# A third coupling cycle ahead of the last value products, and the logarithm ahead of the receptance's tanh, in an RWKV and coupled-FFN kernel on eight cores

## The edit

On TensorE `layer1(2)` goes ahead of `project_r`, and each later step of the third cycle goes one product ahead. On VectorE the second cycle's update goes ahead of `scan_p`, `weighted_v(5)` ahead of `local_numerator`, and the third cycle's update ahead of `weighted_v(7)` and the making of `y`. On ScalarE the Ln and Exp of the denominator come right behind the second cycle's tanh, and the tanh of the receptance comes behind `gelu1(2)`, with the Gelu table loaded.

```diff
@@ ScalarE
             tanh_logit(1)
-            for m in range(M):
-                act.wait_ge(s_rown, m + 1)
-                S.activation(r_tanh[:, m, :], ps[:, R_PAIR + m, :], ACT.Tanh, scale=0.5).then_inc(s_rt, 1)
 
             S.preload_act_table_set(EXP_LN_SET)
             act.wait_ge(s_den, 1)
...
             S.preload_act_table(ACT.Gelu)
             gelu1(2)
+            for m in range(M):
+                act.wait_ge(s_rown, m + 1)
+                S.activation(r_tanh[:, m, :], ps[:, R_PAIR + m, :], ACT.Tanh, scale=0.5).then_inc(s_rt, 1)
             gelu2(2)
@@ VectorE
             weighted_v(4)
-            scan_p()
             coupling(1)
             turn(1)
             update(1)
+            scan_p()
+            weighted_v(5)
             local_numerator()
-            weighted_v(5)
             prefix_share()
             r_over_den()
             shares()
             weighted_v(6)
+            coupling(2)
+            turn(2)
+            update(2)
             weighted_v(7, (0,))
             merge_p(0)
             prefix_y(0)
             weighted_v(7, (1,))
             merge_p(1)
             prefix_y(1)
-            coupling(2)
-            turn(2)
-            update(2)
@@ TensorE
             project_v(5)
+            layer1(2)
             project_r()
-            layer1(2)
+            layer2(2)
             project_v(6, (0,))
-            layer2(2)
+            layer3(2)
             project_v(6, (1,))
-            layer3(2)
+            logits(2)
             project_v(7, (0,))
-            logits(2)
             project_v(7, (1,))
```

## The computation

```python
# attention branch, xx is xn shifted by one token
k = einsum('btc,dc->btd', xn*mix_k + xx*(1-mix_k), Wk)     # v with mix_v, r with mix_r
# WKV: p, q, o carried over the tokens, per channel
y = (A*p + Bc*v_t) / (A*q + Bc);   p = A2*p + B2*v_t;   q = A2*q + B2
s = einsum('btc,dc->btd', sigmoid(r) * y, Wo)

# coupled branch
out = xn
for _ in range(3):
    h = gelu(out @ w1 + b1); h = gelu(h @ w2 + b2); h = gelu(h @ w3 + b3)
    tf = sigmoid(h @ w4 + b4)
    coupling = 0.1 + adaptive_range * (0.7*gf + 0.3*tf - 0.5) * 2
    out = out + coupling * twist(out)        # twist swaps and signs the quarters
return x + s * silu(out)
```

## The kernel as it stood

| | |
|---|---|
| median of 3 runs | 129.5 us (129.39 to 129.66) |
| profiled execution, its own time | 129.8 us |
| its span (slowest core) | 128.0 us (cores 126.7 to 128.0) |
| PE busy | 108.2 us (85%) |
| VectorE (DVE) busy | 91.3 us (71%) |
| ScalarE (ACT) busy | 75.8 us (59%) |
| granted TensorE clock, mean per core | 0.952 to 0.959 |
| chain of waits over the span | PE 54%, ACT 23%, DVE 9%, issue 6%, DMA 4%, POOL 2% |

### Its profile

How to read it: one execution, slowest core, us unless ns; L and a number is a source line. 1 busy time by engine, 2 the same in 40 slices (tenths; PEclk the granted TensorE clock), 3 DMA queues, 4 the chain that set the end, 5 groups by cost and what they waited for, 6 DMA issues and landing times.

```text
span 128.0 us, 1256 instructions; the slowest of 8 cores (126.7 to 128.0 us)
## 1 busy us (share of the span) xinstructions
PE 108.2 (85%) x332; PEld 53.9 (42%) x332; DVE 91.3 (71%) x208; ACT 75.8 (59%) x138; POOL 40.5 (32%) x75
## 2 busy tenths in 40 slices
PE   2994599999999959987879999995999995999900
PEld 2983245354465535525364444442344441424200
DVE  0247099986369798553958099999999999626991
ACT  0308978889667979797959042996230299216030
POOL 5256659869970799041000600000000000000030
PEclk9999779999999999999975699999999999999998
DMA  2899999500000000000000000000000040000004
GB/s 69 196 269 336 271 267 301 162 0 5 5 0 0 0 0 0 0 0 0 0 0 0 0 0 5 0 0 0 3 0 0 0 164 0 0 0 0 0 0 164
DMA packets 7404, 7.09 MB, mean 55 GB/s; under 512 B 787, under 2 KB 6883, under 8 KB 7398
## 3 DMA queue, kind: packets, MB, share of 16 engines
q1 hardware_dynamic: 7216, 6.98, 18.6%
q10 hardware_dynamic: 182, 0.05, 0.3%
HBM read 6.50 MB, written 0.52 MB: 55 GB/s over the span
## 4 chain that ended last, share of the span: by engine, by line
PE 54%; ACT 23%; DVE 9%; issue 6%; DMA 4%; POOL 2%; SPq 0%; DVEq 0%; ACTq 0%; POOLq 0%
PE ps L998 18%; PE ps L1025 15%; PE ps L985 5%; PE ps L1071 5%; PE ps L1064 4%; DMA x_all<-x 4%; PE ps L1022 2%; ACT weight L517 2%; ACT mixed L618 2%; ACT h L497 2%; ACT x_all L488 2%; DVE prev_v L786 2%; ACT weight L489 2%; ACT xn_stage L477 2%; PE ps L1085 1%
## 5 line engine op out<-in xcount | busy, mean ns | idle before, releaser
L998 PE MATMUL ps<-x_all,w_kvr 128*128 128x512 f32 x64 | 29.4, 599 | 0.0
L1025 PE MATMUL ps<-mixed,w_kvr 128*128 128x512 f32 x56 | 29.0, 643 | 0.0
L998 PEld LDWEIGHTS ps<-x_all,w_kvr 128*128 128x128 f32 x64 | 11.8, 190 | 14.8 <-issue 14.8
L461 POOL TENSOR_TENSOR h<-h,x_all 128x512 f32<-128x512 f32 x1 | 1.3, 1266 | 50.9 <-DVE h L961 50.9
L701 DVE SCALAR_TENSOR_TENSOR mixed<-ps,vecs,weight 128x512 f32<-128x512 f32 x14 | 10.5, 749 | 8.4 <-ACT weight L489 8.3
L1025 PEld LDWEIGHTS ps<-mixed,w_kvr 128*128 128x128 f32 x56 | 11.7, 210 | 10.8 <-issue 8.6
L665 DVE BATCH_NORM_STATS2 stats<-x_all 128x6 f32<-128x256 f32 x32 | 11.3, 414 | 5.6 <-DMA x_all<-x 5.6
L485 ACT ACTIVATE prev_v<-ps,one_minus 128x512 f32<-128x512 f32 x14 | 9.7, 690 | 6.0 <-PE ps L985 5.9
L711 DVE TENSOR_REDUCE neg_o<-ps 128x2 f32<-128x1024 f32 x7 | 8.5, 1216 | 6.3 <-PE ps L1025 6.3
L415 POOL TENSOR_SCALAR xn_stage<-x_all,neg_mean,rstd 128x256 f32<-128x256 f32 x20 | 12.7, 644 | 0.7 <-PE ps L985 0.7
L985 PE MATMUL ps<-ident,xn_stage 128*128 128x128 f32 x64 | 8.6, 276 | 4.9 <-ACT xn_stage L477 4.6
(11 more groups left out here) (141 smaller groups left out, 169.0 us busy)
## 6 DMA issues: line engine op xcount, KB each, us to landing
x_all<-x SPq DMA_DIRECT2D x7, 512.0 KB, 9.7
x_all<-x SPq DMA_DIRECT2D x2, 256.0 KB, 4.3
x_all<-x_own_t SPq DMA_DIRECT2D x1, 512.0 KB, 3.2
out<-h SPq DMA_DIRECT2D x2, 256.0 KB, 2.1
w_c<-cn_w SPq DMA_DIRECT2D x1, 256.0 KB, 7.9
w_kvr<-wk_t SPq DMA_DIRECT2D x1, 256.0 KB, 8.1
w_kvr<-wv_t SPq DMA_DIRECT2D x1, 256.0 KB, 9.1
w_kvr<-wr_t SPq DMA_DIRECT2D x1, 256.0 KB, 4.2
```

The lines of the kernel that those rows point to most:

```text
L998: last = mm(ps[:, pair + m, :], w_kvr[:, w, k, m * P:(m + 1) * P], src[:, k, :], start=(k == 0), stop=(k == M - 1))
L1025: last = mm(ps[:, k_pair(n) + m, :], w_kvr[:, 0, k, columns], mixed[:, ring(n, 0), k, :], start=False, stop=(k == M - 1))
```

## A guess before measuring

TensorE set the time from 95 us; after the change VectorE carries the end: `y` at 119.3, then product halves 2.1 and multiply 0.65, add about 122.2 against 124.09, 1.8 us less: 127.7 us, between 127.1 and 128.7.

## Measured

New time over old: 0.9934, so faster.

| | before | after |
|---|---|---|
| median of 8 runs each | 129.44 us | 128.95 us |
| ratio of the changed kernel to the one before | | 0.9934 (95% interval 0.9905 to 0.9963) |
| profiled execution, its own time | 129.8 us | 128.68 us |
| its span; all cores | 128.0 us; 126.7 to 128.0 | 126.9 us; 123.7 to 126.9 |
| granted clock, mean per core | 0.952 to 0.959 | 0.938 to 0.972 |

The change makes the kernel faster by 0.66% (0.37% to 0.95%), which is 0.85 us of 129.44. The ratio leaves out three runs of the changed kernel in which one die (four of the cores) ran longer at a lower clock (134.1 to 137.8 us); the median holds them. Forecast were 127.7 us and at least 127.1, at most 128.7; by the ratio the time is 128.6, and the median 128.95 is outside.

What follows compares the result with a forecast made beforehand.

Steps and rivals of the forecast that it cites:

- the other side: Products with `w_o`: TensorE idles about 2 us ahead of them; were the clock halved, 130.7 us; slower had chance 0.07.
- the longest stop here, 1.57 us: TensorE's stop ahead of `layer2(2)` before the change, waiting for `gelu1`; claimed to have left the clock at full.
- The price of the fall: Products with `w_o` at halved clock: last half 1.7 us more, first push it back as much again, giving 130.7 us.
- TensorE's gain is spent there: VectorE's end: update costs 3.0 us, `weighted_v(7)` starts at 115.9, its halves with `y` end at 119.3, against 119.55.
- Silu is long finished: After `y`, only two product halves, 2.1 us, and the multiply, 0.65, precede the add, at about 122.2 against 124.09.
- the second tanh is followed by its coupling at once: Second tanh ends at 95.95, `coupling(1)` follows instead of at 98.26; state is there when `layer1(2)` begins at 98.7.
- ScalarE's two table loads, logarithm and exponential: Ln, Exp and both loads run on ScalarE from 96 to 100.7 and wait for nothing; `gelu1(2)` ends at 102.9.
- the 1.57 us stop ahead of the third cycle's second layer: TensorE's stop ahead of `layer2(2)`, waiting for `gelu1` behind the receptance's tanh, Ln, Exp and two table loads, vanishes.
- The last value product: On TensorE, value product 7 ends near 115.7, about 1.8 us earlier.
- the weighted sums of tile 7: On VectorE, `weighted_v(7)` starts at 115.9, after the third tanh at 112.9 and an update of 3.0 us.
- The final add at full clock: The add at the end starts at about 122.2, where it started at 124.09, 1.8 us less.
- the one from the end of `y` to the add: From `y`, ending at 119.3, two product halves, 2.1 us, and the multiply, 0.65, bring the add to about 122.2.

## Review

### Why the prediction was right in its order and wrong in its time

**The main cause.** The change is worth 1.78 us on a core that keeps its clock, and nearly nothing on one that doesn't. From the second layer of the second coupling cycle to the issue of the output, the kernel before took 36.43 us (88.39 to 124.82), the changed one 34.65 us on a core at full clock (87.60 to 122.25) and 36.35 us on a core whose TensorE clock fell to 0.50 (87.42 to 123.77). The clock fell on five of eight cores, ahead of the last products, where TensorE now stops for 2.03 us; the products took 5.37 us instead of 3.67. With one extra, unused product put into that stop the clock held on all cores and the kernel took 127.57 us, ratio 0.9849 to before (0.9791 to 0.9908), against 0.9934 (0.9905 to 0.9963) for the change: with the stop filled the gain is 1.5% instead of 0.7%.

**The step that failed** is the weighing of the other side. The forecast time took the products with `w_o` at full clock. It said that "the longest stop here, 1.57 us, left the clock at full", and so gave the fall, of which it saw the place and the length of the stop ("idles about 2 us"), a small chance; measured, the clock fell there on five of eight cores. But 1.57 us was the longest stop of the second stage on the slowest core, and on another it was longer. On core 5 of the kernel before, the second layer of the second cycle came behind one of 2.38 us and shows the fall at full size:

```profile
86.56 3.60 PE L1071 MATMUL ps<-h,w_c 128*128 128x512 f32 x4 [2.38 <-ACT h L497]
```

There the four records took 3.60 us, on the other seven cores, behind about 1.40 us, 1.98. A stop of 2 us was thus outside what the row of 1.57 us could vouch for, and another core's row of the same trace said so.

**The price of the fall was too high.** The prediction gave 3.0 us (130.7 against 127.7), having counted 1.7 for the last half of the products and "as much again" for the first (these terms would even give 131.1). Measured is 1.70 in all (5.37 - 3.67; VectorE's wait for the first half, 3.16 against 1.46). The 1 us slices of core 4 of the changed kernel show the clock down from about 117.9 to 121.3 us (0.93, 0.50, 0.50, 0.50, 0.86), so it came back before the products ended at 122.4: the price was half of the 3.4 us for which the clock was down, and not in proportion to all eight records.

**VectorE's update, in front of `y`, earned nothing.** The change puts the third update ahead of the making of `y`, and the prediction had it that TensorE's gain is spent there and that the end gains because Silu is long finished. The gain is there at full clock, but this move does not make it, and the order without it was not priced. With the update put back behind `y`, all else as changed, the final add ends 35.17 us after the second layer of the second cycle, against 35.18 with it in front at full clock: the update, some 3.0 us of VectorE work, stands in series with the end either ahead of `y` or ahead of Silu. What differs is TensorE's stop, 0.23 against 2.03 us. So without this part the kernel took 127.97 us (0.9867), and this part alone, on the kernel before, 132.26 us (one run), with a stop of 3.74 us.

**What held, and where 1.78 was luck.** Counted from the second layer of the second cycle, the third cycle's first layer starts after 10.30 us (forecast 10.3), as the second tanh is followed by its coupling at once. ScalarE's two table loads, logarithm and exponential run under products, and the 1.57 us stop ahead of the third cycle's second layer is gone. The last value product ends after 27.58 us (forecast 27.3), the weighted sums of tile 7 start after 27.77 (forecast 27.5), and the stop is 2.03 us (forecast about 2). The final add at full clock starts after 34.18 us (forecast 33.8, before 35.70), so 1.52 us earlier and not the 1.89 that lie between the predicted 122.2 and 124.09. The step that was too short is the one from the end of `y` to the add: it took 3.11 us (31.07 to 34.18), where 2.1 and 0.65 were given, which also add up to 122.05 and not 122.2. The other 0.25 us of the 1.78 come from the final add itself, 1.00 us instead of 1.25, which the prediction did not have: it overlaps GpSimd's add of the other half for 0.45 us instead of 0.71. That 1.78 us meet the forecast 1.8 is in this part luck.

**Why the gain isn't nil.** The time is that of the slowest core, and cores reach the second cycle at different times: 85.95 to 88.02 us in the changed kernel's profile, through work that the change doesn't touch. A part of that spread is another fall of the clock, in the first stage: from 60 to 76 us the mean granted clock was 0.79 on core 6 and 0.89 on the other seven. First core 6, then core 4:

```profile
60.00:76.00 16.00, 14.84 (x34) 7.22 (x33) 10.64 (x25) 10.10 (x23) 2.17 (x1) 0.79 0.00 0
```

```profile
60.00:76.00 16.00, 14.84 (x40) 7.09 (x39) 11.23 (x26) 11.13 (x24) 2.17 (x1) 0.89 0.00 0
```

Read in slices of a quarter of a microsecond, core 6 stood at 0.50 for 6.8 us and the others for 3.4, which by estimate put core 6 back by half of the difference, 1.7 us. Core 6, the latest, kept its clock at the last products and spanned 125.8 us; with that fall too it would by estimate have ended about 1.7 us later, at 127.5. Core 4, earlier by 0.6 us but with the fall, ended last at 126.9. So what an execution gains depends on which cores fall. This is read from one profiled execution of each kernel and not shown for the others; it fits a measured 0.85 us between the 0.08 of a core that falls and the 1.78 of one that doesn't. Of the 1.1 us by which the two profiled spans differ, 0.97 is core 4's earlier arrival (87.42 against 88.39), not the tail.

The Trainium skill, page "TensorE: Matmul & The Clock Gate", Part 1 (The HAM clock gate), states that the half clock is the engine's default and that activity releases it; the runs agree, in that unused products in the stop kept the clock at 1.00 on eight of eight cores. Its section "Loop structure matters more than you think" sets back-to-back products against a wait between them, with an idle time of 8 us as the bad case; here 2.03 us were enough on five of eight cores.

**What stays open:** why three cores kept their clock through 2.03 us and one through 3.74 us in the same execution as others that lost it. No run here separates what these cores did differently. So the length of the stop makes the fall likely here and does not decide it alone.

### What to carry to other kernels

When a reorder takes a stop out of TensorE's stream, look where the next one opens and how long it is, and read the granted clock of every core around stops of that length, not only of the slowest core. Of two orders with equal sums on the path, take the one that leaves TensorE the shorter stop; where none does, a product that nobody reads, in a free PSUM bank and short enough to end before the wait does, kept the clock here. The cores of one execution do not fall together, and the time is that of the slowest, so a profile of that core alone shows one case of several.

### What the runs showed of the hardware

A stop of 2.03 us let TensorE's granted clock fall to 0.50 on 5 of 8 cores, one of 3.74 us on 7 of 8, one of 1.17 us on none. The same shows at another stop, ahead of the second layer of the second cycle: in the six profiled executions it was about 1.40 us on 40 cores, whose next four records took at most 1.99 us on all, and 2.38 to 2.41 us on 8 cores, of which 5 took 3.53 to 3.60 us and 3 kept 1.98 or 1.99.

Which cores have the longer stop there goes with an earlier fall. Between 60 and 76 us the same 40 cores stood at 0.50 for about 3.4 us (33 cores) or 6.8 us (7 cores), and the same 8 cores kept 1.00. So a core that kept its clock reached the wait for the Gelu earlier and stopped 1 us longer. Ahead of that earlier fall TensorE had no stop over 0.47 us from 62 us on (1.37 us at 60.6 on one core); what it did between the full products were three groups of products with one column each, in the network that makes the global gate.

When the fall came differs. In the changed kernel and in the one with the move alone it came about 0.5 to 1.2 us into the products behind the stop on 11 of the 12 cores that fell, and 0.1 us ahead of them on the twelfth (core 4 of the changed kernel: products from 117.03, clock down from about 117.9). At the stop of 2.38 to 2.41 us it came 0.1 to 0.3 us before that stop ended, on all five that fell. Core 5 of the kernel before, whose products start at 86.56:

```profile
86.00:87.00 1.00, 0.44 (x1) 0.44 (x2) 1.00 (x5) 0.51 (x1) 0.00 (x0) 0.71 0.00 0
```

In both cases the work behind the stop pays: 1.70 us on core 4 of the changed kernel and on core 0 of the one with the move alone (5.37 us for eight records instead of 3.67), 1.62 us on core 5 of the kernel before (3.60 us for four records instead of 1.98).

VectorE's final add, of two tiles in SBUF, waits out GpSimd's add of the other half. GpSimd's takes 1.26 or 1.27 us on every core; VectorE's took 0.80 to 1.25 us, and in all 48 profiled cores that is its overlap with GpSimd's add (0.25 to 0.71 us) plus 0.53 to 0.56 us. The GpSimd rows of core 7 before, where the final add runs from 124.09 for 1.25 us, and of core 4 after the change, where it runs from 123.30 for 1.00:

```profile
123.53 1.27 POOL L461 TENSOR_TENSOR h<-h,x_all 128x512 f32<-128x512 f32 x1 [50.87 <-DVE h L961]
```

```profile
122.48 1.27 POOL L461 TENSOR_TENSOR h<-h,x_all 128x512 f32<-128x512 f32 x1 [49.38 <-DVE h L961]
```
